# Moving small statistics to VectorE and expert preparation to other places in a one-core transformer block

### Which function is being tuned?

```python
h = layer_slice[input_ids]                       # gather, (8, 2048, 64)
h = h + attention(layernorm(h))                  # one head, causal, rope on 16 of 64 columns
h = h + ffn(layernorm(h))

def layernorm(x):                                # over the 64 columns
    m = mean(x); v = var(x)
    return (x - m) / sqrt(v + 1e-5)

def ffn(x):                                      # flat tokens; route: one expert per 256 tokens
    h = relu(x @ Wi.T + bi)
    for l in range(2):
        shared = h @ Ws[l].T + bs[l]
        routed = sum(where(route == e, h @ Wr[l, e].T + br[l, e], 0) for e in range(16))
        h = relu(shared + routed + h)
    return h @ Wo.T + bo
```

### Which lines change?

The mean (times 1/64) and the variance (times 1/64, plus epsilon) are computed by VectorE right behind its reduction, after a drain of its own. GpSimd keeps the centring, the power and the scaling; its drains between them go, and a semaphore `ln_rstd` stands between the power and the scaling. A one-column "gate" multiply ahead of the gathers goes. The route rows are made at the end of VectorE's prologue, by the same instructions, behind a load with a semaphore of its own. The sums of expert weights are made at steps 0 to 6 of iteration 1, and the waits for them stand at step 8 (DMA queue) and step 9 (TensorE).

```diff
-                if s == 0 and is_it(b, 1):
+                if s == 8 and is_it(b, 1):
                     sp.wait_ge(ready, 4)
...
             def prologue():
-                nc.gpsimd.memset(gate[:, :], 0.0)
-                for n, x in enumerate((1.0 / D, EPS, -0.5)):
-                    nc.gpsimd.memset(lnc[:, n:n + 1], x)
+                nc.gpsimd.memset(lnc[:, :], -0.5)
                 nc.gpsimd.drain()
                 pool.wait_ge(rows_ready, 1)
-                nc.gpsimd.tensor_tensor(gate[:, :], gate[:, :], gate[:, :], ALU.mult)
...
             def centre(n, src):
-                p, st = nc.gpsimd, stat[n]
-                p.tensor_tensor(st[:, 1, :], st[:, 0, :], lnc[:, 0:1].broadcast_to([P, TILES]), ALU.mult)
-                p.drain()
-                p.tensor_tensor(xn[n][:, :, :], src, st[:, 1, :].unsqueeze(2).broadcast_to([P, TILES, D]),
+                nc.gpsimd.tensor_tensor(xn[n][:, :, :], src, stat[n][:, 1, :].unsqueeze(2).broadcast_to([P, TILES, D]),
                                 ALU.subtract).then_inc(ln_xc[n], 1)
 
             def deviation(n, tiles):
-                p, st = nc.gpsimd, stat[n]
-                for row, op in ((2, ALU.mult), (3, ALU.add), (4, ALU.pow)):
-                    if row > 2:
-                        p.drain()
-                    ins = p.tensor_tensor(st[:, row + 1, tiles], st[:, row, tiles],
-                                          lnc[:, row - 2:row - 1].broadcast_to([P, tiles.stop - tiles.start]), op)
-                return ins
+                st = stat[n]
+                return nc.gpsimd.tensor_tensor(st[:, 5, tiles], st[:, 4, tiles],
+                                               lnc[:, 0:1].broadcast_to([P, tiles.stop - tiles.start]), ALU.pow)
...
                 if nb:
-                    nc.gpsimd.drain()
+                    pool.wait_ge(ln_rstd[0], nb - 1)
...
-                    deviation(0, slice(0, TILES))
+                    deviation(0, slice(0, TILES)).then_inc(ln_rstd[0], 1)
...
-                    deviation(1, slice(0, TILES))
-                    nc.gpsimd.drain()
+                    deviation(1, slice(0, TILES)).then_inc(ln_rstd[1], 1)
+                    pool.wait_ge(ln_rstd[1], b)
                     normalise(1, xn[1][:, :, :])
                 if s == 1 and looks:
                     pool.wait_ge(hres_in, 16 * (b + 1))
-                    nc.gpsimd.tensor_tensor(gate[:, :], gate[:, :], gate[:, :], ALU.mult)
...
-                if s == 0 and is_it(b, 1):
+                if s == 9 and is_it(b, 1):
                     pe.wait_ge(ready, 4)
...
                 for n in range(2):
                     v.memset(O[n][:, :, :], 0.0).then_inc(out_dma[n], 16)
+                expert_rows()
+
+            def expert_rows():
+                v = nc.vector
+                dve.wait_ge(route_in, 16)
+                v.tensor_copy(route_f[:, 0], route_i[:, :])
+                v.drain()
+                v.tensor_scalar(route_f[:, 1], route_f[:, 0], 0.0, None, ALU.is_ge)
+                v.tensor_scalar(route_f[:, 2], route_f[:, 0], float(N_EXPERTS - 1), None, ALU.is_le)
+                v.drain()
...
+                v.tensor_scalar(route_e[:, :], route_f[:, 0], float(N_EXPERTS), None, ALU.add)
...
             def sums(n, which, src):
-                nc.vector.tensor_reduce(stat[n][:, 2 * which, :], src, AX.X, ALU.add).then_inc(
-                    (ln_sum if which == 0 else ln_var)[n], 1)
+                v, st = nc.vector, stat[n]
+                v.tensor_reduce(st[:, 2 * which, :], src, AX.X, ALU.add)
+                v.drain()
+                if which == 0:
+                    v.tensor_scalar(st[:, 1, :], st[:, 0, :], 1.0 / D, None, ALU.mult).then_inc(ln_sum[n], 1)
+                else:
+                    v.tensor_scalar(st[:, 4, :], st[:, 2, :], 1.0 / D, EPS, ALU.mult, ALU.add).then_inc(ln_var[n], 1)
...
-                    v.tensor_reduce(st[:, 2, tiles], squares[:, tiles, :], AX.X, ALU.add).then_inc(half_var, 1)
+                    v.tensor_reduce(st[:, 2, tiles], squares[:, tiles, :], AX.X, ALU.add)
+                    v.drain()
+                    v.tensor_scalar(st[:, 4, tiles], st[:, 2, tiles], 1.0 / D, EPS, ALU.mult, ALU.add).then_inc(half_var, 1)
...
-                if is_it(b, 0) and s >= 10:
-                    mlp_weights(s - 10)
+                if is_it(b, 1) and s < 7:
+                    for part in ((0, 1), (2,), (3,), (4,), (5,), (6,), (7, 8))[s]:
+                        mlp_weights(part)
```

More of the change, by code:

```diff
@@ L165, in tower_kernel @@
         rows_all = sb("rows_all", [P, P], I32)
-        gate = sb("gate", [P, 1])
-        lnc = sb("lnc", [P, 3])
+        lnc = sb("lnc", [P, 1])
         G = [sb(f"G{n}", [P, TILES, D]) for n in range(2)]
@@ L212, in tower_kernel @@
         load2 = sem("load2")
+        route_in = sem("route_in")
         ready = sem("ready")
@@ L232, in tower_kernel @@
         ln_sq = [sem(f"ln_sq{n}") for n in range(2)]
+        ln_rstd = [sem(f"ln_rstd{n}") for n in range(2)]
         ln_x = [sem(f"ln_x{n}") for n in range(2)]
@@ L383, in prologue @@
                 sp.dma_start(wi_sb[:, :], wi).then_inc(load, 16)
-                sp.dma_start(route_i[:, :], route).then_inc(load2, 16)
+                sp.dma_start(route_i[:, :], route).then_inc(route_in, 16)
                 sp.dma_start(bi_sb[:, :], bi).then_inc(load2, 16)
@@ L484, in first_deviation @@
                 pool.wait_ge(first_var, 4 * nb + c + 1)
-                nc.gpsimd.tensor_tensor(st[:, 5, tiles], st[:, 4, tiles], lnc[:, 2:3].broadcast_to([P, TPB]),
+                nc.gpsimd.tensor_tensor(st[:, 5, tiles], st[:, 4, tiles], lnc[:, 0:1].broadcast_to([P, TPB]),
                                         ALU.pow).then_inc(first_rstd, 1)
             def centre(n, src):
-                p, st = nc.gpsimd, stat[n]
-                p.tensor_tensor(st[:, 1, :], st[:, 0, :], lnc[:, 0:1].broadcast_to([P, TILES]), ALU.mult)
-                p.drain()
-                p.tensor_tensor(xn[n][:, :, :], src, st[:, 1, :].unsqueeze(2).broadcast_to([P, TILES, D]),
+                nc.gpsimd.tensor_tensor(xn[n][:, :, :], src, stat[n][:, 1, :].unsqueeze(2).broadcast_to([P, TILES, D]),
                                 ALU.subtract).then_inc(ln_xc[n], 1)
             def deviation(n, tiles):
-                p, st = nc.gpsimd, stat[n]
-                for row, op in ((2, ALU.mult), (3, ALU.add), (4, ALU.pow)):
-                    if row > 2:
-                        p.drain()
-                    ins = p.tensor_tensor(st[:, row + 1, tiles], st[:, row, tiles],
-                                          lnc[:, row - 2:row - 1].broadcast_to([P, tiles.stop - tiles.start]), op)
-                return ins
+                st = stat[n]
+                return nc.gpsimd.tensor_tensor(st[:, 5, tiles], st[:, 4, tiles],
+                                               lnc[:, 0:1].broadcast_to([P, tiles.stop - tiles.start]), ALU.pow)
             def normalise(n, dst):
@@ L876, in prologue @@
                     v.memset(O[n][:, :, :], 0.0).then_inc(out_dma[n], 16)
+                expert_rows()
[7 more added lines that the diff above has]
+                v.drain()
+                v.tensor_tensor(route_f[:, 1], route_f[:, 1], route_f[:, 2], ALU.mult)
+                v.tensor_scalar(route_f[:, 0], route_f[:, 0], -1.0, float(N_EXPERTS), ALU.max, ALU.min)
+                v.drain()
+                v.tensor_scalar(route_f[:, 0], route_f[:, 0], float(-N_EXPERTS), None, ALU.add)
+                v.drain()
+                v.tensor_tensor(route_f[:, 0], route_f[:, 0], route_f[:, 1], ALU.mult)
+                v.drain()
+                v.tensor_scalar(route_e[:, :], route_f[:, 0], float(N_EXPERTS), None, ALU.add)
             def mlp_weights(part):
@@ L881, in mlp_weights @@
                 if part == 0:
-                    dve.wait_ge(load2, 16 * 11)
+                    dve.wait_ge(load2, 16 * 10)
                     for layer in range(N_LAYERS):
@@ L888, in mlp_weights @@
                     e = slice(2 * part - 2, 2 * part)
[L889 to L905, removed]
-            def sums(n, which, src):
-                nc.vector.tensor_reduce(stat[n][:, 2 * which, :], src, AX.X, ALU.add).then_inc(
-                    (ln_sum if which == 0 else ln_var)[n], 1)
+                    ins = v.tensor_tensor(experts[:, e, :], experts[:, e, :],
+                                          experts[:, N_EXPERTS:N_EXPERTS + 1, :].broadcast_to([P, 2, EW]), ALU.add)
+                    if part == N_EXPERTS // 2:
+                        ins.then_inc(ready, 1)
+            def sums(n, which, src):
+                v, st = nc.vector, stat[n]
+                v.tensor_reduce(st[:, 2 * which, :], src, AX.X, ALU.add)
+                v.drain()
+                if which == 0:
+                    v.tensor_scalar(st[:, 1, :], st[:, 0, :], 1.0 / D, None, ALU.mult).then_inc(ln_sum[n], 1)
+                else:
```

(1 more changed line is left out.)

### What did one profiled run look like?

The page is one execution under the profiler, slowest core; times in us unless marked ns, Lnnn a source line. Parts: engine busy times, 40 slices in busy tenths (PEclk is TensorE's granted clock), DMA queues, the critical chain, the costliest instruction groups (busy, mean ns, idle before and its releaser), DMA issues.

```text
span 665.4 us, 9281 instructions
## 1 busy us (share of the span) xinstructions
PE 599.5 (90%) x2926; PEld 380.7 (57%) x2926; DVE 354.6 (53%) x800; ACT 335.3 (50%) x541; POOL 328.3 (49%) x419
## 2 busy tenths in 40 slices
PE   0477889799999999999999999999999999999937
PEld 0354444455666576665666566656665566645526
DVE  4577767664456635664457535663557444651141
ACT  5122344255664565455654566456545565456525
POOL 5775452568526753578346752677255310241120
PEclk9998899799999999999999999999999999999969
DMA  6553555005520345114521453124510542001011
GB/s 84 69 134 77 141 100 133 3 9 137 133 63 15 73 135 121 19 36 114 135 64 10 97 152 78 20 60 96 146 45 1 127 127 56 25 17 49 17 64 32
DMA packets 52722, 50.16 MB, mean 75 GB/s; under 512 B 26115, under 2 KB 37187, under 8 KB 52675
## 3 DMA queue, kind: packets, MB, share of 16 engines
q1 hardware_dynamic: 48578, 45.37, 24.5%
q0 software_dynamic: 4096, 4.20, 7.5%
HBM read 7.47 MB, written 4.19 MB: 18 GB/s over the span
## 4 chain that ended last, share of the span: by engine, by line
PE 83%; DVE 7%; issue 5%; POOL 2%; ACT 1%; DVEq 1%; DMA 1%; POOLq 0%
PE Y L711 19%; PE S L692 10%; PE S L693 9%; PE M L766 8%; PE F L801 8%; PE S L766 5%; PE T L737 4%; PE F L806 4%; PE F L781 4%; PE T L742 2%; PE F L789 2%; POOL G L476 1%; DVE pm L989 1%; PE F L792 1%; DVE M L986 1%
## 5 line engine op out<-in xcount | busy, mean ns | idle before, releaser
L600 ACT ACTIVATE prob<-S 128x1024 f32<-128x1024 f32 (+2 forms) x160 | 143.4, 896 | 144.1 <-PE S L693 142.3
L711 PE MATMUL Y<-prob,X 128*64 128x512 f32 (+3 forms) x640 | 160.9, 559 | 0.0
L692 PE MATMUL S<-Q,K 128*128 128x512 f32 (+1 forms) x320 | 129.4, 408 | 13.0 <-issue 7.8
L476 POOL DMA_INDIRECT G<-in_table,rows_all x128 | 126.4, 988 | 29.3 <-issue 24.7
L693 PE MATMUL S<-Q,K 128*128 128x512 f32 (+1 forms) x320 | 116.7, 369 | 0.0
L989 DVE TENSOR_REDUCE pm<-M 128x1 f32<-128x512 f32 x88 | 60.7, 690 | 65.5 <-PE M L766 65.1
L989 DVE TENSOR_REDUCE pm<-S 128x1 f32<-128x512 f32 x104 | 70.5, 687 | 40.2 <-PE S L766 40.0
L692 PEld LDWEIGHTS S<-Q,K 128*128 128x128 f32 x320 | 60.9, 190 | 35.8 <-issue 22.5
L502 POOL TENSOR_TENSOR stat<-stat,lnc 128x16 f32<-128x16 f32 (+1 forms) x45 | 47.9, 1064 | 62.4 <-DVE stat L969 25.2
L766 PEld LDWEIGHTS M<-K,Q 128*128 128x128 f32 x145 | 27.7, 191 | 85.1 <-issue 41.1
L766 PE MATMUL M<-K,Q 128*128 128x512 f32 (+2 forms) x145 | 68.8, 474 | 0.3 <-DVE pm L989 0.3
(11 more groups left out here) (146 smaller groups left out, 829.0 us busy)
## 6 DMA issues: line engine op xcount, KB each, us to landing
K<-QKh SPq DMA_DIRECT2D x64, 128.0 KB, 2.3
Q<-QKh SPq DMA_DIRECT2D x64, 128.0 KB, 2.4
wexp<-experts SPq DMA_DIRECT2D x60, 129.0 KB, 2.9
K<-QKl SPq DMA_DIRECT2D x32, 128.0 KB, 2.4
Q<-QKl SPq DMA_DIRECT2D x32, 128.0 KB, 2.6
H<-G SPq DMA_DIRECT2D x8, 512.0 KB, 3.2
out<-O SPq DMA_DIRECT2D x32, 128.0 KB, 2.0
G<-in_table,rows_all POOLq DMA_INDIRECT x128, 3.4
```

What stands on the lines that cost most here:

```text
L476: nc.gpsimd.indirect_dma_start(out=G[nb % 2][:, t, :], out_offset=None, in_=table_rows, in_offset=bass.IndirectOffsetOnAxis(ap=rows_all[:, ...
L600: nc.scalar.activation(prob[s % PBUF][:, first:end], S[s % 2][:, first:end], ACT.Exp).then_inc(p_ready, 1)
L692: nc.tensor.matmul(dst, K1[par][:, ks], Q1[par][:, qs], start=True, stop=False)
L711: ins = nc.tensor.matmul(Y[D * half:D * half + D, q0:q0 + w], X[par][:, part[0], :], prob[s % PBUF][:, col:col + w], start=first and not ( ...
```

### How fast was the old version?

| | before |
|---|---|
| median of 3 runs | 666.08 us (665.94 to 667.02) |
| profiled execution, its own time | 667.13 us |
| its span | 665.4 us |
| PE busy | 599.5 us (90%) |
| DVE busy | 354.6 us (53%) |
| ACT busy | 335.3 us (50%) |
| POOL busy | 328.3 us (49%) |
| mean granted TensorE clock | 0.979 |
| chain that ended last | PE 83%, DVE 7%, issue 5%, POOL 2% |
| PE waits, longest | L789 for X2s of L976 10.2 us (once), L734 for X of L937 9.5, L670 8.0, L692 "issue" 7.8 (two) |

### Did it help?

Change in run time: -0.65%.

The changed kernel takes 662.79 us (median of 7 runs, 661.17 to 663.67) against 666.53 us of the kernel before (7 runs, 664.10 to 669.78): ratio 0.9935, 95% interval 0.9910 to 0.9959. The profiled execution took 661.67 us with a span of 659.9 us, at a mean granted TensorE clock of 0.989; before it was 667.13 us, 665.4 us and 0.979. The two profiled executions are thus 5.5 us apart, more than the medians; what follows splits those 5.5 us.

A forecast was written before the change was run, and what follows sets the result against it. The prediction took TensorE, busy for 90% of the span, to set the pace. Its terms, -3.5 (turn with iteration 0), -0.3 (opening), -0.4 (end) and +0.7 (iteration 1), were summed to -3.5 us: 662.5 us, range 658.8 to 665.8.

The forecast's parts named there:

- That steady work does not count: Six evenly paced middle iterations: work taken off GpSimd or VectorE moves nothing unless TensorE waits for it.
- The turn: Iteration 0 to 1: TensorE's 4.47 us stop and slower clock shrink; about 3.5 us won in all, with iteration 0's relief.
- a branch with 4 to 5 us: At the turn, dropping the drain starts the centring earlier: stop about 3 us shorter, 1 to 2 us of slow clock gone.
- one with 0.5 us: At the turn, the centring does not start earlier: only about 0.5 us won there, plus about 1.3 us from moved sums.
- The sums leaving iteration 0: Second half of iteration 0: eight sums of 727 ns leave VectorE, about 1.3 us won.
- The sums coming into iteration 1: Seven steps of iteration 1: 6.3 us of sums join VectorE's work for the maxima, 0.7 us lost.
- its slow side: Centring stays late, GpSimd holds three moved sums 1.5 us each, TensorE stops: about 668.5 us; chance of slower 0.09.
- Opening and closing: Opening: gate goes, route rows fit VectorE's wait, 0.3 us won; closing path: shorter wait for the deviation, 0.4 us won.

### Why the prediction came out right, and where it erred

662.5 us were predicted, with a range of 658.8 to 665.8 us, and 662.79 us measured. (3.5 us off the 666.08 us known then is 662.6.) The largest gain was looked for at the right place and for the right reason. But most terms of the sum were off, two gains and one loss had no term, and that the sum was met so closely is luck: the errors cancelled.

**The main cause.** The kernel is faster because TensorE's stop at the turn from iteration 0 to iteration 1 fell from 4.47 to 1.00 us, with no fall of the clock behind it: 5.9 us in the profiled runs. The stop hung on a drain of GpSimd between the mean and the centring of batch 2, which took 4.09 us; behind it came the squares, their sum, the maxima, the scores. With the mean and this drain put back into the changed kernel it took 668.37 us; with the mean and a semaphore in place of the drain, 662.89 us. The expert part of the change is needed too, because the route rows stood in front of the same sum: with only the layer norm part of the change the kernel took 664.03 us and the stop was 2.77 us, and with only the expert part (route rows and sums of weights moved) it took 666.42 us, no faster than before, and the stop was 3.97 us. Their gains at the turn, 2.6 and 0.7 us, do not add up to the 5.9 us of both together: two late things in front of one wait have to go together.

**That steady work does not count.** The prediction began by saying that in the six evenly paced middle iterations work taken off GpSimd or VectorE moves nothing unless TensorE waits for it. True of what is taken off, but the change also puts a drain and a small operation on VectorE, and in each iteration one of them stands directly in front of a maximum that TensorE waits for. The sum had no term for it. It cost 0.24 to 0.27 us per iteration at step 5, 1.5 of the 1.9 us lost over iterations 2 to 7; where the other 0.4 us went was not followed up. With the variance back on GpSimd behind semaphores the step cost nothing more, and four of five iterations took 73.02 to 73.09 us instead of 73.22 to 73.62.

**The turn.** Place and mechanism were right, down to the condition that dropping the drain would let the centring start earlier. It was sized at about 3.5 us with the relief of iteration 0, as a middle between a branch with 4 to 5 us and one with 0.5 us. The first branch held: 3.5 us of stop and 2.4 us of slow clock. In the 4.2 us behind the stop of 4.47 us the granted clock was 0.50 (the 1.2 GHz level); behind the stop of 1.00 us it was 1.00 (2.4 GHz). The cut in stop was priced well, the clock too low.

**The sums leaving iteration 0.** Predicted 1.3 us; the one wait of that size in that half only fell from 1.32 to 0.96 us, and 0.4 us were won. With only the expert part of the change 0.6 us were won there, and with only the layer norm part, which puts the mean on VectorE in front of that wait, 0.26 us were lost.

**The sums coming into iteration 1.** Predicted 0.7 us lost; 2.3 us were lost (2.5 us with the expert part alone, nothing with the norm part alone). The step that was mis-sized is what stands behind the sums. Most of it, 1.7 us, was lost at one place: two sums of weights, 1.50 us together, and the small operation of the variance came to stand between a sum of squares and a maximum, and TensorE stopped for 1.59 us where it had not stopped before. The rest was lost in two pieces of about 0.3 us, at a wait of 0.51 us for a maximum and at a sum of 0.69 us that was held to 1.79 us beside GpSimd's centring. The Trainium skill, "SBUF — State Buffer", section "SBUF: two separate sides", says that GpSimd and a VectorE operation with two inputs in SBUF share a pair of ports as an exclusive lock held for the whole instruction; this trace agrees, the held sum ending at 132.72 beside a centring from 129.89 to 132.17. The prediction had named such holding for its slow side, at 1.5 us each for three sums, after a route operation of 1.87 us beside a centring of 1.90 us; one sum was held, by 1.1 us, and TensorE felt about 0.3 us of it.

**Opening and closing.** 0.3 and 0.4 us were predicted. The gate operation went and the route rows took 1.9 us and fitted into VectorE's wait, as the prediction had it, and TensorE's first value product came 0.27 us earlier. But in the other kernels without the gate and with the same place for the route rows it came between 0.66 us earlier and 2.07 us later, so the size of this term is not shown; what moves that start was not followed up. On the closing path 3.13 us became 2.69, 0.44 us: that term was right.

**What no term had.** In iteration 0, 1.7 us were won within two chunks at a stop and the clock behind it: before the change the clock was granted at 0.51 from 74.5 to 78.0 us, behind a stop of 2.21 us, and after it at 1.00, behind a stop of 2.01 us. The kernel with the norm part alone also had the stop of 2.21 us and a clock of 0.51; the five other kernels, all with the expert part moved, had stops of 1.95 to 2.00 us there and no fall. Why that stop is 0.2 us shorter was not followed up, and one profile of each kernel is no proof that it always is. The 1.3 us behind the last chunk that the closing path does not explain had no term either.

### What carries over to other kernels?

Ask of each drain on an engine that also issues gathers how many gathers lie behind it: on GpSimd here it cost 0.15 us plus 0.082 us per gather since the drain before, 4.09 us in front of a chain that ended at TensorE. A semaphore of the operation that is really needed left a gap of 0.08 us there, and a drain that has to stay can be paid for early, in a wait that is there anyway. When small operations move to another engine, look in the new queue at what stands right behind them: 0.24 us in front of a maximum was paid in every iteration, and two sums of weights in front of one cost 1.4 us, while a 4 us drain where GpSimd waited anyway cost next to nothing (663.54 us, against 662.89 us with a semaphore).

### What did the runs show of the hardware?

- GpSimd's drain: the gap in front of the next operation was 0.15, 0.23, 0.31, 1.05, 1.29 and 4.09 us for 0, 1, 2, 11, 14 and 48 indirect gathers since the drain before it. An added drain right behind the 48th gather brought the later one to 0.14 us and the kernel from 668.37 to 663.54 us. Where a gather was more recent, the next operation started 3.3 to 3.6 us after the start of that gather and the gap was up to 2.05 us. What GpSimd does in that time was not seen.
- The profile calls these gaps "issue", with no releaser, so a drain is found only by the code between the two operations.
- TensorE's clock: after stops of 4.47, 4.21, 3.97 and 2.77 us it was granted at 0.50 to 0.55 for the next 4 us or so, and after stops of 1.00 and 1.01 us at 1.00. In iteration 0 it was 0.51 for 3.5 us soon after stops of 2.21 us, and 1.00 after stops of 1.95 to 2.01 us.
- A VectorE sum of 0.69 us (two inputs, 128x516) took 1.79 us beside GpSimd's centring, and a 1x64 operation of the route rows took 1.87 us beside one of 1.90 us.
